# Taking the values of linear attention out of PSUM on ScalarE instead of VectorE

## The diff under test

The function `v_out` moves from VectorE's program to ScalarE's. It is an activation of kind Copy with the same scale, the same source and the same destination, and it waits besides for the eviction before it, so that `p_free` counts in order. In ScalarE's list blocks 0, 1 and 2 stand after the normalisation of the next input, with the tanh steps and the sums of weights between them, and block 3 stands after the first two exponentials. VectorE gets two waits on `p_free`, ahead of the low halves of the keys and of the first queries.

```diff
@@ -756,6 +756,13 @@
                 act.wait_ge(v_sql, h4 + g + 1)
                 A(sq[:, g % 2, :], src[g % 2][:, :], ACT.Square, scale=SQ_DOWN).then_inc(a_sq, 1)
 
+            def v_out(n, u, s):
+                act.wait_ge(p_full, u + 4 + s + 1)
+                act.wait_ge(pe_kv, 4 * n + s + 1)
+                act.wait_ge(p_free, u + 4 + s + 2)
+                A(vv[:, s, :, 0:DH], proj[s % 2][:, :].rearrange("p (h c) -> p h c", h=HEADS), ACT.Copy,
+                  scale=QK_DOWN).then_inc(p_free, 1)
+
             def exp_k(n, f, s, h):
                 act.wait_ge(f_free, f + 2 * s + h + 3)
                 v = kp[:, s % 2, h * D:(h + 1) * D]
@@ -888,12 +895,16 @@
                             normalise(n + 1, 0)
                 for s in range(1, SUB):
                     normalise(n + 1, s)
+                v_out(n, u, 0)
                 if after_ffn:
                     tanh_step(4 * n - 3)
                 if late:
                     tanh_step(16 * b - 3 + t)
+                v_out(n, u, 1)
                 if setup in (0, 2):
                     weight_sums(setup // 2, 1)
+                v_out(n, u, 2)
+                if setup in (0, 2):
                     weight_sums(setup // 2, 2)
                 def q_high(s):
                     if first_q:
@@ -905,6 +916,7 @@
                     for h in range(2):
                         exp_k(n, f, s, h)
                     if s == 0:
+                        v_out(n, u, 3)
                         if first_q:
                             act.wait_ge(g_o, 16 * b + 2)
                         if setup == TB - 1:
@@ -1228,12 +1240,6 @@
                                            ALU.mult).then_inc(v_rt1, 1)
                 after(ROOT_STEPS)
                 v.tensor_tensor(rsb[:, :], ssb[:, :], rt_y[:, :], ALU.mult).then_inc(v_root, 1)
-
-            def v_out(n, u, s):
-                dve.wait_ge(p_full, u + 4 + s + 1)
-                dve.wait_ge(pe_kv, 4 * n + s + 1)
-                v.tensor_scalar(vv[:, s, :, 0:DH], proj[s % 2][:, :].rearrange("p (h c) -> p h c", h=HEADS),
-                                QK_DOWN, None, ALU.mult).then_inc(p_free, 1)
 
             def k_minus_norm(n, f, s, h):
                 dve.wait_ge(f_full, f + 2 * s + h + 1)
@@ -1508,6 +1514,7 @@
                     silu_rows(e, 0)
                 else:
                     x_stats(n + 1)
+                    dve.wait_ge(p_free, u + 2)
                     for g in range(KD):
                         split_low(u, h4, g)
                         if g == 0 and setup != 0:
@@ -1520,17 +1527,14 @@
                 if setup == 0:
                     low_weights(2)
                     low_weights(3)
-                v_out(n, u, 0)
                 if after_ffn:
                     y_rows(e + 1, 1, n)
                 if late:
                     y_rows(16 * b - 3 + t, t + 1, 4 * b)
-                v_out(n, u, 1)
                 sums_out(r)
                 if setup in (1, 3):
                     make_negative(setup // 2, 0)
                 roots(r)
-                v_out(n, u, 2)
                 if setup in (1, 3):
                     make_negative(setup // 2, 1)
                 dve.wait_ge(v_root, r + 1)
@@ -1549,8 +1553,6 @@
                 for s in range(SUB):
                     for h in range(2):
                         k_minus_norm(n, f, s, h)
-                    if s == 0:
-                        v_out(n, u, 3)
                     xT_out(n + 1, soff, s)
                     if after_ffn and s == 1:
                         silu_rows(e + 1, 1)
@@ -1571,6 +1573,8 @@
                         if s < 3:
                             make_ternary(1, s + 1)
                     if first_q:
+                        if s == 0:
+                            dve.wait_ge(p_free, b * PU + PI[0] + 2)
                         split_low(snap(dve, b * PU + PI[0]), h4 + 4, s, qk0)
                         square_low(h4 + 4, s)
                 if setup == 0:
```

## The computation

```python
def reference(x, w_qkv, w_out, b_out, rf, W_fc, ln_w, ln_b, W_proj):
    xn = layernorm(x)                                  # (4, 2048, 512)
    q, k, v = split_heads(xn @ w_qkv.T)                # 16 heads of 32
    phi = lambda t: exp(t @ rf.T / sqrt(64) - norm(t)) # 64 features
    qf, kf = phi(q), phi(k)
    kv = einsum('bhnf,bhnd->bhfd', kf, v)
    att = einsum('bhnf,bhfd->bhnd', qf, kv) / (einsum('bhnf,bhf->bhn', qf, kf.sum(2)) + 1e-6)
    s = merge_heads(att) @ w_out.T + b_out
    h = layernorm(gelu(xn @ ternary(W_fc).T), ln_w, ln_b) @ ternary(W_proj).T
    return x + s * silu(h)
# ternary(W) = sign(W) * min(round(|W| / mean|W|), 1)
```

## Baseline

| | |
|---|---|
| median of three runs | 2076.58 us |
| profiled execution: time, span | 2077.2 us, 2075.4 us |
| TensorE busy (PE) | 1965.0 us, 95% |
| VectorE busy (DVE) | 1585.7 us, 76% |
| ScalarE busy (ACT) | 984.4 us, 47% |
| GpSimd busy (POOL) | 447.2 us, 22% |
| mean granted clock of TensorE | 0.986 |

### Profiler output for the unedited kernel

How to read it: one execution, slowest core, us unless ns; L and a number is a source line. 1 busy time by engine, 2 the same in 40 slices (tenths; PEclk the granted TensorE clock), 3 DMA queues, 4 the chain that set the end, 5 groups by cost and what they waited for, 6 DMA issues and landing times. The chain is left out here.

```text
span 2075.4 us, 40002 instructions
## 1 busy us (share of the span) xinstructions
PE 1965.0 (95%) x13752; PEld 922.5 (44%) x13752; DVE 1585.7 (76%) x2854; ACT 984.4 (47%) x1680; POOL 447.2 (22%) x434
## 2 busy tenths in 40 slices
PE   3888999999999999999999999999999999999995
PEld 1454344444455433444445544344445553344442
DVE  6888775688987676578897777568888868657888
ACT  3453434555544344455554343355554334345553
POOL 2333000022244200012244410002224420001223
PEclk9999999999999999999999999999999999999998
DMA  5130000011111000001011000001111100000011
GB/s 179 62 123 1 1 1 11 0 61 41 41 42 52 1 1 8 4 21 61 31 41 57 26 1 1 11 1 61 39 38 47 46 7 1 1 10 21 31 41 61
DMA packets 33403, 66.57 MB, mean 32 GB/s; under 512 B 3190, under 2 KB 3324, under 8 KB 32764
## 3 DMA queue, kind: packets, MB, share of 16 engines
q1 hardware_dynamic: 33276, 64.89, 9.2%
HBM read 48.10 MB, written 16.78 MB: 31 GB/s over the span
## 5 line engine op out<-in xcount | busy, mean ns | idle before, releaser
L372 PE MATMUL bank<-wpj,arena 128*128 (+1 forms) x2048 | 485.0, 379 | 2.7 <-ACT xat L727 1.4
L372 PE MATMUL bank<-xT,wfc 128*128 (+1 forms) x2048 | 481.8, 379 | 0.0
L727 ACT ACTIVATE arena<-bank 128x512 f32<-128x512 f32 (+1 forms) x536 | 308.0, 595 | 313.8 <-PE bank L372 291.8
L372 PE MATMUL bank<-xT,wqkv 128*128 128x512 f16 (+1 forms) x1536 | 355.7, 385 | 17.3 <-DVE xT L1133 7.0
L727 ACT ACTIVATE arena<-arena,wn 128x512 f16<-128x512 f32 x256 | 184.8, 722 | 288.0 <-PE bank L372 285.2
L1388 DVE SCALAR_TENSOR_TENSOR arena<-arena,wn 128x512 f16<-128x512 f32 x256 | 209.3, 817 | 139.3 <-ACT arena L727 134.1
L372 PEld LDWEIGHTS bank<-wpj,arena 128*128 128x128 f16 x2048 | 195.9, 98 | 253.4 <-ACT xat L727 18.2
L372 PEld LDWEIGHTS bank<-xT,wfc 128*128 (+1 forms) x2048 | 199.1, 98 | 241.2 <-issue 3.2
L372 PEld LDWEIGHTS bank<-xT,wqkv 128*128 128x128 f16 x1536 | 145.8, 99 | 211.7 <-issue 39.9
L1397 DVE TENSOR_TENSOR arena<-arena 128x512 f32<-128x512 f32 x240 | 213.0, 888 | 0.0
L982 POOL TENSOR_TENSOR xat<-xat,S (+1 forms) x63 | 93.9, 1491 | 431.0 <-DVE xat L1442 431.0
(11 more groups left out here) (162 smaller groups left out, 2230.6 us busy)
## 6 DMA issues: line engine op xcount, KB each, us to landing
S<-in_L_attn_x SPq DMA_DIRECT2D x17, 1024.0 KB, 5.3
kvb<-in_L_attn_x SPq DMA_DIRECT2D x64, 256.0 KB, 2.6
out<-xat SPq DMA_DIRECT2D x64, 256.0 KB, 2.1
S<-in_L_attn_w_qkv SPq DMA_DIRECT2D x3, 1024.0 KB, 7.8
S<-in_L_ffn_W_fc SPq DMA_DIRECT2D x3, 1024.0 KB, 4.8
S<-in_L_ffn_W_proj SPq DMA_DIRECT2D x3, 1024.0 KB, 8.0
xat<-in_L_attn_w_out SPq DMA_DIRECT2D x1, 1024.0 KB, 12.2
xat<-in_L_ffn_W_fc SPq DMA_DIRECT2D x1, 1024.0 KB, 4.7
```

Source lines behind the costliest of these rows:

```text
L372: return nc.tensor.matmul(o, lhsT, rhs, start=start, stop=stop, skip_group_check=True, **kw)
L727: return nc.scalar.activation(o, i, f, **kw)
```

## Expected

The prediction took TensorE, busy 95% of the span, to set the pace and counted its waits: 4.5, 2.4, 2 and 3 us, summed as 12 us, less 1.5 us for moved waits, gave 2066 us, between 2059 and 2073 us.

## On the chip

Change in run time: -0.28%.

The kernel takes 2071.38 us after the change, the median of ten runs (2069.98 to 2073.60), against 2077.10 us before in the same measurement. The ratio is 0.9972, with a 95% interval from 0.9963 to 0.9982, so the change saves 5.7 us, and by the interval at least 3.7 us. The forecast was 2066 us between 2059 and 2073 us: the direction and the range hold, and the gain is about half of the 10.6 us that were forecast.

A forecast was written before the change was run, and what follows sets the result against it.

The forecast's parts named there:

- Its way to the other side: In-order ScalarE holds values back; TensorE waits 1 us more in each of 16 tiles, about 2085 us; slower: chance 0.05.
- 1.5 us to each tile behind the feed-forward stage: Three such tiles: about 1 us less wait for the norms plus the copy's 0.35 us, 4.5 us together.
- 0.35 us to each middle tile: Six middle tiles: TensorE's wait for the copy of the first transposed block goes, 2 us together.
- 1.36 us were expected, the two evictions: Behind the feed-forward stage: two evictions fewer ahead of the norms' subtraction, leaving about 1 us of its 2.39 us wait.
- the step that failed: First tile: the 3.95 us wait and the 5.06 us product both go, with 3 us kept as gain.
- ScalarE's sums of weights: First tile: these sums come to bind once the eviction wait goes, so only 3 us are kept.
- The second tile was given 1.2 us: Second tile: VectorE also makes the ternary weights without a pause; about 1.2 us gain, 2.4 us with the fourth.
- The fourth, from which 1.2 us more were expected: Fourth tile: VectorE also makes the ternary weights without a pause; about 1.2 us gain, 2.4 us with the second.
- The allowance: Whole kernel: 1.5 us taken off the 12 us sum for waits that move elsewhere.

## Looking back

### Why the prediction was right in direction and twice too large

(In this section the lead of a kernel at some point of its trace is how much earlier it starts the same work there than the kernel before. The four key tiles of the first sequence are the first to the fourth, those of the second the fifth to the eighth, and so on.)

**The main cause.** The kernel became faster mainly because the third and the fourth block of values no longer stand in VectorE's list ahead of the subtraction of the norms and of the copy of the transposed input, for which TensorE waits. With these two blocks alone moved to ScalarE, the twelve key tiles of the later sequences gained 6.95 us in the trace, and with all four moved they gained 6.99 us. With the first two blocks alone they gained 0.15 us. The traces before and after differ by 4.8 us: 1.4 us from the first sequence, and the 7.0 us of the later key tiles less 3.4 us that were lost behind them. In the first sequence it is the other way round: the first two blocks alone put it 1.94 us ahead, and the last two alone left it 0.71 us behind. So the times of these two kernels, 2074.13 and 2073.55 us, do not tell the blocks apart; the traces do. In the later sequences VectorE's load is not the cause, since half of it was moved each time. That the place alone can do it in part was shown by putting the two evictions later in VectorE's own list. The wait for the norms in the fifth tile fell from 2.39 to 1.55 us there too, but the kernel took 2081.27 us, as TensorE then waited 1.38 us and more for the banks that the late evictions still held.

The Trainium skill, in Perfetto Trace Analysis, section Optimizing Scalar/DVE Operations, says that moving work from VectorE to ScalarE may make sense if VectorE is saturated. Here VectorE was busy for 76% of the span and the move paid all the same, through the place of two evictions in its list.

**What bounds the kernel, and the way to count it.** The prediction counted TensorE's waits instead of the 43.7 us of evictions. That held: 43.7 us left VectorE's list and the kernel gained 5.7 us. Its way to the other side, ScalarE holding values back, shows little: TensorE's waits for ScalarE in the group that holds the evictions rose from 3.4 to 5.2 us over the span. The time that it gave for this does not add up, as 1 us more in each of 16 tiles on 2076.58 us is about 2093 us and not 2085 us.

**The later sequences.** The prediction gave 1.5 us to each tile behind the feed-forward stage and 0.35 us to each middle tile, 6.5 us in all; measured were 7.0 us up to the end of the key tiles. That the two are so close is in part luck. The wait for the norms behind the feed-forward stage fell by 0.84 us, from 2.39 to 1.55 us, where 1.36 us were expected, the two evictions. With the wait for the copy behind it that tile gained 1.25 us in all in the second sequence. In the third and fourth it gained about 1.9 and 1.8 us, and about 0.6 us of each came from TensorE's clock (below), which the prediction did not count. In the middle tiles the wait that it named did not go: in the sixth tile the wait for the copy fell only from 0.35 to 0.29 us, as VectorE no longer comes late there but itself waits 0.82 us for the transposes. The six tiles gained about 2 us all the same, as forecast, from shorter stalls, such as a wait of 0.17 us for a later subtraction of the norms in the sixth tile; the rest was not followed.

**The first sequence: the step that failed.** The prediction gave 5.4 us to it, 3 us of them to the first tile, and named ScalarE's sums of weights as what would bind that tile. The first sequence ended 1.4 us ahead in the trace. TensorE's wait of 3.95 us for the first eviction became one of 3.76 us for the norms. Both stood behind the same two splits of weights on VectorE, which the change leaves where they were: the sums of squares are read only at 60.87 us, when the splits are done. So the subtraction of the norms began at 66.52 us, only 1.24 us earlier than in the trace of the kernel before:

```profile
67.76 1.29 DVE L1241 TENSOR_TENSOR arena<-bank,nk 128x512 f32<-128x512 f32 x2
```

The half clock that had stretched the product behind the old wait to 5.06 us (granted clock 0.50 between 60 and 66 us) came behind the new wait, between 69 and 72 us. With the two splits replaced by a fill with zeros the wait was gone and the clock stayed at 1.00 in that tile, the first tile ended 5.96 us ahead instead of 1.37 us, and the kernel took 2067.00 us. With ScalarE's sums cut to 8 columns of 512 the wait stayed at 3.76 us and the first tile ended 1.00 us ahead. The sums do take back gain, but in the third tile, which lost 1.2 us of lead and no longer did so when they were short. The second tile was given 1.2 us and gained 1.95 us, of which 0.65 us were lost again before the third tile's first transposes. TensorE's waits for the norms came to 5.2 us in it before the change and after; what got shorter, beside the wait of 0.35 us for the copy that is gone, is its stretch at half clock (0.50 between 108 and 117 us before, and between 110 and 113 us after), so much of this gain seems to come from the clock, and not from the cause that the prediction gave. The fourth, from which 1.2 us more were expected, gained nothing: its lead went from 1.58 to 1.38 us. That term had no wait behind it: in the trace before TensorE does not wait for the norms in that tile, but 4.11 us for a low half of the first queries, which the change leaves on VectorE. The first line is from the kernel before, the second from the kernel after:

```profile
187.82 5.12 PE L372 MATMUL bank<-xT,wqkv 128*128 128x512 f16 x12 [4.11 <-DVE S L1194]
...
186.10 5.30 PE L372 MATMUL bank<-xT,wqkv 128*128 128x512 f16 x12 [3.93 <-DVE S L1206]
```

A part of the 3.76 us goes with GpSimd's work: VectorE's instructions on the way to the norms are longer beside it. Beside a subtraction of 1.15 us on GpSimd the two small scalings of the roots took 1.31 us, and 0.39 us in the sixth tile; the first step of the roots took 0.90 us, and 0.20 us in the first tile before the change. The Trainium skill, in SBUF — State Buffer, section Who interferes with whom, says that a VectorE instruction with two inputs in SBUF contends with a GpSimd instruction that reads SBUF, and that one of VectorE's two-port modes contends with GpSimd too; the trace agrees: the last multiplication of the roots, which has two inputs, took 0.51 us beside a GpSimd scaling of 0.65 us, and takes 0.23 us elsewhere. The same happens in the middle tiles, where VectorE comes to the roots sooner than before: their first step takes 0.410 us on the mean, and 0.225 us before. What this alone costs was not run by itself.

**The half clock moved: a term that the prediction lacked.** In each of the three later sequences TensorE's granted clock falls once from 2.4 to 1.2 GHz for a few microseconds. Before the change this came, in the third and fourth sequences, right behind the waits for the norms, at about 1087 and 1582 us, among the short products and other waits of a key tile. After the change it came in the query stage, at about 1205 and 1700 us, behind a wait of 2.30 us for the roots of the first queries; before, the product behind that wait (2.31 us there) had run at the full clock. The view by stretches of time shows it for the kernel before (stretch, length, busy us of TensorE's matmuls and weight loads, VectorE, ScalarE and GpSimd with counts, granted clock, DMA share, GB/s):

```profile
1087.00:1091.00 4.00, 3.67 (x65) 3.23 (x66) 2.72 (x5) 1.33 (x2) 2.35 (x3) 0.58 0.02 4
1205.00:1209.00 4.00, 3.22 (x32) 1.51 (x30) 3.38 (x12) 1.08 (x2) 0.62 (x1) 1.00 0.00 0
1209.00:1213.00 4.00, 2.47 (x15) 1.30 (x16) 3.76 (x14) 0.00 (x0) 0.00 (x0) 1.00 0.01 2
```

The same view of the kernel after:

```profile
1087.00:1091.00 4.00, 3.16 (x68) 2.55 (x69) 2.81 (x6) 2.17 (x4) 1.59 (x2) 1.00 0.93 347
1205.00:1209.00 4.00, 4.00 (x15) 1.56 (x13) 2.79 (x7) 0.00 (x0) 0.00 (x0) 0.57 0.00 0
```

In that stretch the kernel after runs a product of twelve matmuls for the queries, which took 2.75 us before; from its timeline:

```profile
1204.82 0.40 PE L480 MATMUL bank<-ident,nrm 128*128 128x128 f16 x4 [2.30 <-DVE nrm L1272]
1205.05 4.44 PE L372 MATMUL bank<-xT,wqkv 128*128 128x512 f16 x12
1209.42 0.39 PE L372 MATMUL bank<-nrmT,nsel 64*128 64x512 f16 x2
```

In the kernel before:

```profile
1210.53 0.40 PE L480 MATMUL bank<-ident,nrm 128*128 128x128 f16 x4 [2.31 <-DVE nrm L1266]
1210.76 2.75 PE L372 MATMUL bank<-xT,wqkv 128*128 128x512 f16 x12
```

It takes 4.44 us now, 1.7 us more, in each of these two sequences, and the lead shows it: it fell from 5.71 us at the end of the twelfth key tile to 4.03 us at the thirteenth, and from 6.59 us at the end of the sixteenth to 4.8 us at the end. In the key tile the slow stretch had cost less. From the first to the last transposition the tile behind the feed-forward stage took 10.20 us with it in the third sequence before the change, and 9.56 us without it in the second, 0.64 us more. So the move of the slow stretch costs about 1 us net in each of the two sequences. In the third and fourth sequences the slow stretch lay in the query stage with the whole change, with the third and fourth blocks alone, with the first sequence left as before, and with the two cuts in the first sequence's work; in all of these the wait for the norms had shrunk. It lay in the key tile, as before, when only the first two blocks were moved and the wait had stayed at 2.39 us. With the order changed on VectorE there was none, though the wait had shrunk. What decides this was not tried by itself, so the link stays an observation, and each trace is one execution. Over 31 executions of the kernel before, its mean granted clock went from 0.985 to 0.990 and its time from 2074.27 to 2077.63 us, so its slow stretches are not the same in all of them.

**The allowance.** The prediction took 1.5 us off its sum of 12 us for waits that move elsewhere. That was the right kind of term and too small: by the trace the first sequence gave 4 us less than its share, and 3.4 us of lead were lost behind the key tiles of the third and fourth sequences, against about 1.3 us that the same move of the slow stretch had given back in these tiles.

### What to carry to other kernels

Look not at how busy an engine is but at which of its instructions another engine waits for, and move or put off what stands ahead of exactly those; here two evictions of four carried the whole gain of twelve tiles. Where two waits stand behind the same block of work, as the evictions and the norms stood behind the splits of the weights, taking one out of the way uncovers the other, so price the second before counting the first. When a wait gets shorter, look also at where TensorE's slow stretch lies afterwards, in the stages too that the change does not touch: here it moved with the wait in five traces of kernels with a shorter wait, and in a sixth, with only the order changed, it was gone from the third and fourth sequences.

### What was not expected of the hardware

The slow stretch of TensorE is not tied to one place in the program. The same product behind the same wait of 2.3 us ran in 2.75 us before the change and in 4.44 us after it, at a granted clock of 1.00 and of 0.57. And putting two evictions later in VectorE's list made the kernel 0.25% slower although the mean granted clock of its profiled execution was 0.989, against 0.986 for the kernel before.
